# A transformer block on one core: the next item's z rows are made before attention, and the filler products of attention are dealt out in another order

**Profiler page.** One profiled execution on the slowest core, in us unless ns is written; L12 is line 12 of the kernel. 1 busy time (PEld: TensorE's weight loads), 2 busy tenths in 40 slices (PEclk: granted clock), 3 DMA queues, 4 the chain that ended last, 5 costly groups with the idle time before them and its releaser, 6 DMA issues.

```text
span 2944.1 us, 50698 instructions
## 1 busy us (share of the span) xinstructions
PE 2723.4 (93%) x20030; PEld 1499.8 (51%) x20030; DVE 1915.4 (65%) x3760; ACT 1427.0 (48%) x2339; POOL 639.1 (22%) x1310
## 2 busy tenths in 40 slices
PE   7959999999999999999999999999999999999989
PEld 5534555545555554545545455554545555455544
DVE  3584756758576684857658485775857567585762
ACT  3472554626355362644537264453735546273541
POOL 1141221303122030312304031130312213031220
PEclk9759999999999999999999999999999999999999
DMA  4212020121202012020111202011020200202000
GB/s 129 58 65 51 19 69 8 30 51 30 58 9 62 19 33 55 23 65 9 51 29 30 58 23 65 9 39 42 30 58 19 69 8 30 51 30 58 12 26 15
DMA packets 61309, 117.61 MB, mean 40 GB/s; under 512 B 19344, under 2 KB 19344, under 8 KB 60560
## 3 DMA queue, kind: packets, MB, share of 16 engines
q1 hardware_dynamic: 55392, 112.77, 14.3%
q10 hardware_dynamic: 5680, 1.60, 0.3%
HBM read 46.69 MB, written 16.78 MB: 22 GB/s over the span
## 4 chain that ended last, share of the span: by engine, by line
PE 70%; DVE 18%; issue 4%; POOL 4%; ACT 3%; ACTq 1%; DMA 0%; SPq 0%; POOLq 0%; DVEq 0%
PE dense L740 21%; PE dense L713 17%; PE dense L754 13%; DVE pt_lo L943 6%; PE score L795 4%; DVE rmax L1031 4%; PE trans L665 3%; ACT pt_hi L496 2%; PE dense L767 2%; PE value L817 2%; PE score L800 2%; DVE st L962 1%; POOL small L406 1%; PE trans L740 1%; PE trans L767 1%
## 5 line engine op out<-in xcount | busy, mean ns | idle before, releaser
L539 ACT ACTIVATE probs<-trans,small 128x512 f32<-128x512 f32 (+1 forms) x704 | 520.4, 739 | 367.6 <-PE trans L665 350.8
L754 PE MATMUL dense<-w_hi,g_all 128*128 128x512 f16 x2048 | 654.6, 384 | 44.9 <-DVE out_sb L1059 44.9
L943 DVE TENSOR_TENSOR pt_lo<-probs,pt_hi 128x512 f16<-128x512 f32 (+1 forms) x704 | 493.0, 700 | 145.1 <-ACT pt_hi L496 138.5
L1031 DVE TENSOR_REDUCE rmax<-score 128x1 f32<-128x384 f32 (+3 forms) x704 | 436.6, 633 | 51.7 <-PE score L800 51.4
L435 POOL TENSOR_SCALAR_AFFINE_SELECT probs<-probs 128x128 f32<-128x128 f32 (+2 forms) x704 | 274.1, 390 | 797.0 <-ACT probs L539 796.8
L529 ACT ACTIVATE probs<-dense,b,small 128x512 f32<-128x512 f32 x240 | 186.6, 777 | 488.4 <-PE dense L740 488.4
L496 ACT ACTIVATE pt_hi<-probs 128x512 f16<-128x512 f32 (+1 forms) x704 | 407.7, 579 | 19.0 <-POOL probs L435 17.6
L754 PE MATMUL dense<-w_lo,g_all 128*128 128x512 f16 x1024 | 394.5, 385 | 0.0
L740 PE MATMUL dense<-h_hi,w_hi 128*128 128x512 f16 x960 | 364.6, 380 | 1.4 <-DVE h_lo L932 1.4
L740 PE MATMUL dense<-h_lo,w_hi 128*128 128x512 f16 x960 | 364.5, 380 | 0.0
L740 PE MATMUL dense<-h_hi,w_lo 128*128 128x512 f16 x960 | 364.4, 380 | 0.0
(11 more groups left out here) (176 smaller groups left out, 4481.6 us busy)
## 6 DMA issues: line engine op xcount, KB each, us to landing
stacks<-g_all SPq DMA_DIRECT2D x384, 128.0 KB, 2.4
xn<-in_x SPq DMA_DIRECT2D x64, 256.0 KB, 2.9
out<-out_sb SPq DMA_DIRECT2D x64, 256.0 KB, 2.1
base<-in_x SPq DMA_DIRECT2D x60, 256.0 KB, 2.8
g_all<-in_L_cond_W SPq DMA_DIRECT2D x4, 2048.0 KB, 8.6
stacks<-max_rows SPq DMA_DIRECT2D x128, 4.0 KB, 1.7
base<-in_x ACTq DMA_DIRECT2D x2, 512.0 KB, 5.4
stacks<-in_L_cond_Wq SPq DMA_DIRECT2D x1, 1024.0 KB, 8.3
```

Source lines behind the costliest of these rows:

```text
L539: act.activation(probs[:, g % 3, 0:width], trans_ps[g % 2][:, 0:width], ACT.Exp, bias=log_p, scale=exp_scale).then_inc(exp_done, 1)
L754: mm = pe.matmul(ff_ps[:], gsrc[:, j, t * P:(t + 1) * P], wsrc[:, j], start=(n == 0), stop=(n == F_MMS - 1))
L943: dve.tensor_tensor(pt_lo[:, g % 3, 0:width], probs[:, g % 3, 0:width], pt_hi[:, g % 3, 0:width], ALU.subtract).then_inc(p_low, 1)
L1031: dve.tensor_reduce(rmax[:, qt % 2, j:j + heads, dt], ps, AX_X, ALU.max).then_inc(maxed, 1)
```

**Starting point.**

| quantity | value |
|---|---|
| median of 3 runs | 2944.22 us (2941.63 to 2946.18) |
| profiled execution, its own time | 2945.85 us |
| profiled execution, span | 2944.1 us |
| mean granted TensorE clock | 0.969 |
| busy: TensorE / VectorE / ScalarE / GpSimd | 2723.4 / 1915.4 / 1427.0 / 639.1 us |
| chain that ended last: TensorE / VectorE / issue / GpSimd | 70% / 18% / 4% / 4% |
| one middle item (projection at 1114.2 to the next at 1288.2) | 174.0 us, TensorE busy 164.68, VectorE 116.94 |
| z rows on VectorE in that item: statistics (x4) / norm (x4) | 2.7 us / 2.2 us |

**Task.**

```python
h = layernorm(x, gamma1, beta1)
Q, K, V = h @ Wq + bq, h @ Wk + bk, h @ Wv + bv          # 16 heads of 32
attn = softmax(where(causal, Q @ K.T / sqrt(32), -inf))
x1 = x + (attn @ V) @ Wo + bo
h2 = layernorm(x1, gamma2, beta2)
ff = gelu(h2 @ W1 + b1, approximate=False) @ W2 + b2      # 512 -> 2048 -> 512
out = x + gate * (x1 + ff - x)
```

**Patch.** The z rows leave the steps of attention. Tiles 0 and 1 get their statistics and norms during the projection, tiles 2 and 3 during the first feed-forward half, and all four are turned and split in the first feed-forward half, in a bank of the transposed scores (`trans_ps[0]`). The x loads move with them. For the first item, which has no feed-forward half ahead of its attention, the same sequence runs before its step 0. The fillers are now F tile 0, W tile 0, F tile 1, W tile 1 and so on, with 4 in each of the first seven steps and 5 in the other forty. One more score group is made in the first feed-forward half, the hand-over of the maxima of query tile 1 comes one step later, that of tile 2 one step earlier (in step 8), that of tile 3 in step 24. VectorE's eviction of an F tile comes first in its step.

```diff
-FEED_USES = [("S", g) for g in range(7)] + [("G", 0)] + [("S", g) for g in range(7, 12)]
+FEED_USES = [("S", g) for g in range(7)] + [("G", 0)] + [("S", g) for g in range(7, 13)]
 FEED_FROM = FJ - len(FEED_USES)
-STEP_USES = {0: [("S", 12), ("G", 1), ("S", 13)], 9: [("G", 2), ("S", 29)], 25: [("G", 3)]}
-STEP_USES.update({s: [("S", 12 + 2 * s), ("S", 13 + 2 * s)] for s in range(1, 8)})
-STEP_USES.update({s: [("S", 20 + s)] for s in range(8, 24) if s != 9})
+STEP_USES = {s: [("S", 13 + 2 * s), ("S", 14 + 2 * s)] for s in range(8)}
+STEP_USES.update({s: [("S", 21 + s)] for s in range(8, 23)})
+STEP_USES[1].insert(1, ("G", 1))
+STEP_USES[8].append(("G", 2))
+STEP_USES[24] = [("G", 3)]
...
-QUOTA = [5] * 8 + [4, 4, 4, 5] * 4 + [5] * 4 + [5, 5, 5, 6] * 4 + [5, 5, 6]
+QUOTA = [4] * 7 + [5] * 40
...
-W_AT = {11: 0, 24: 1, 37: 2}
...
-    FILLERS.append(_w[:_n] + _f[:QUOTA[_s] - _n])
...
+_jobs = [(kind, t, n) for t in range(TT) for kind, count in (("F", F_MMS), ("W", W_MMS if t < TT - 1 else 0))
+         for n in range(count)]
+FILLERS = [_jobs[sum(QUOTA[:s]):sum(QUOTA[:s + 1])] for s in range(STEPS)]
...
-NORMS = {("h2", 0): (16, 17, 19), ("z", 0): (20, 21, 22), ("z", 1): (26, 27, 28), ("h2", 1): (29, 30, 31),
-         ("z", 2): (32, 34, 35), ("z", 3): (39, 40, 41), ("h2", 2): (42, 43, 44)}
-ROW_ORDER = list(NORMS)
+NORMS = {("h2", 0): (16, 18, 20), ("h2", 1): (28, 30, 31), ("h2", 2): (40, 42, 44)}
+Z_TAIL_STATS, Z_TAIL_NORM = {6: 0, 8: 1}, {7: 0, 9: 1}
+Z_STATS, Z_NORM, Z_TURN = {4: 2, 9: 3}, {6: 2, 11: 3}, {0: 0, 3: 1, 8: 2, 13: 3}
+ROW_ORDER = [("z", t) for t in range(TT)] + list(NORMS)
...
@@ scalar engine: feed_1 @@
                 for j in range(FJ):
+                    if j in Z_TURN and not last_item:
+                        high(f + 1, ("z", Z_TURN[j]))
                     act.wait_ge(f1_filled, FJ * f + j + 1)
...
@@ tensor engine @@
+            def ahead(i, j, first):
+
+                if j >= FEED_FROM:
+                    score_use(i, j - FEED_FROM, first)
+                if j in Z_TURN:
+                    job = ("z", Z_TURN[j])
+                    pe.wait_ge(side_low, side(i, job))
+                    side_turn(i, job, trans_ps[0])
...
                 if first:
                     pe.wait_ge(half_read, 1)
-                    for u in range(len(FEED_USES)):
-                        score_use(i, u, first)
+                    for j in range(FJ):
+                        ahead(i, j, first)
...
@@ vector engine @@
                     if not first:
                         tail_step(i, j)
+                        z_rows(i, Z_TAIL_STATS.get(j), Z_TAIL_NORM.get(j))
...
+            def z_rows(i, stats, normed):
+
+                n = TT + 2 * TT * i + 1
+                if stats is not None:
+                    dve.wait_ge(x_in[stats % 2], 16 * (TT // 2 * i + stats // 2 + 1))
+                    row_statistics(n + stats, 0, xn[:, stats % 2])
+                if normed is not None:
+                    norm(n + normed, 0, xn[:, normed % 2], xn[:, normed % 2], z_ready)
+
+            def ahead(i, j):
+
+                if j >= FEED_FROM:
+                    score_read(i, j - FEED_FROM)
+                if j in Z_TURN:
+                    low(i, ("z", Z_TURN[j]))
...
                 for s in range(STEPS):
+                    if s in F_EVAC and not first:
+                        output_rows(i - 1, F_EVAC[s])
                     if 2 <= s <= NG + 1:
                         probs_low(i, s - 2)
                     for _ in STEP_USES.get(s, ()):
                         score_read(i, u)
                         u += 1
-                    if s in F_EVAC and not first:
-                        output_rows(i - 1, F_EVAC[s])
```

More of the change, by code:

```diff
@@ L79 @@
 F_MMS, W_MMS = 3 * FJ, 3 * DK
-QUOTA = [5] * 8 + [4, 4, 4, 5] * 4 + [5] * 4 + [5, 5, 5, 6] * 4 + [5, 5, 6]
+QUOTA = [4] * 7 + [5] * 40
 assert sum(QUOTA) == TT * F_MMS + (TT - 1) * W_MMS and len(QUOTA) == STEPS
-CTX_EVAC = {5: (0, 0), 6: (0, 1), 8: (0, 2), 11: (1, 0), 14: (1, 1), 16: (1, 2), 22: (2, 0), 28: (2, 1), 32: (2, 2),
+CTX_EVAC = {5: (0, 0), 6: (0, 1), 7: (0, 2), 11: (1, 0), 14: (1, 1), 16: (1, 2), 22: (2, 0), 28: (2, 1), 32: (2, 2),
             38: (3, 0), 44: (3, 1), STEPS: (3, 2)}
 assert all(s >= PART_LAST[part] + 4 for s, part in CTX_EVAC.items())
-CTX_AT = {0: 9, 1: 17, 2: 33}
-W_AT = {11: 0, 24: 1, 37: 2}
[L90 to L96, removed]
-    FILLERS.append(_w[:_n] + _f[:QUOTA[_s] - _n])
-    _w, _f = _w[_n:], _f[QUOTA[_s] - _n:]
-assert not _w and not _f
+CTX_AT = {0: 9, 1: 18, 2: 33}
+_jobs = [(kind, t, n) for t in range(TT) for kind, count in (("F", F_MMS), ("W", W_MMS if t < TT - 1 else 0))
+         for n in range(count)]
+FILLERS = [_jobs[sum(QUOTA[:s]):sum(QUOTA[:s + 1])] for s in range(STEPS)]
 def step_of(kind, t):
@@ L129 @@
 CTX_TURN = {t: s for s in range(STEPS) for kind, t in SIDE[s] if kind == "ctx"}
-W_START = {t: s for s, t in W_AT.items()}
+W_START = {t: min(s for s in _W_STEPS if any(x[:2] == ("W", t) for x in FILLERS[s])) for t in range(TT - 1)}
 assert all(f < w for f, w in zip(F_EVAC, W_EVAC))
@@ L142, with on_trans @@
 SPLIT_2 = {STAT_2 + 2 + n: k for n, k in enumerate(QUARTERS)}
-_ORDER = [("ctx", TT - 1), ("h2", TT - 1)] + [job for jobs in SIDE for job in jobs]
-FIRST_SIDE, LAST_SIDE = _ORDER[2], _ORDER[-1]
+_ORDER = [("ctx", TT - 1), ("h2", TT - 1)] + [("z", t) for t in range(TT)] + [job for jobs in SIDE for job in jobs]
+LAST_SIDE = _ORDER[-1]
+def on_trans(job):
+    return job[0] == "z" or job[1] == TT - 1
 def side(i, job):
@@ L306, in stack_parts, with load_x @@
                                          qk_parts[DH * j:DH * (j + 1), m, kind]).then_inc(stacked, 16)
-            def load_x(i, nxt, t):
+            def load_x(i, t):
                 before = side(i, ("z", t - 2)) if t >= 2 else side(i - 1, ("z", t + 2))
                 sp.wait_ge(side_filled, before + 1)
-                sp.dma_start(xn[:, t % 2], x_rows[nxt, t]).then_inc(x_in[t % 2], 16)
+                sp.dma_start(xn[:, t % 2], x_rows[min(i + 1, B - 1), t]).then_inc(x_in[t % 2], 16)
             def store_out(f, t):
@@ L328, in rows_out, with steps @@
                 sp.dma_start(base[:, t], x_rows[i, t]).then_inc(res_in[t % 2], 16)
-            def steps(i, nxt, first=False):
+            def steps(i, first=False):
+                load_x(i, 2)
+                load_x(i, 3)
+                if i + 1 < B:
+                    load_x(i + 1, 0)
                 guard_rows(i, 0)
+                if i + 1 < B:
+                    load_x(i + 1, 1)
                 for s in range(STEPS):
@@ L337, in steps @@
                         rows_out(i, F_EVAC[s])
-                    for job in SIDE[s]:
-                        if job in (("z", 0), ("z", 1)):
-                            load_x(i, nxt, job[1] + 2)
                     if first and s in W2_LOAD:
@@ L346, in steps, with iteration @@
                         sp.dma_start(w2_stage[:, rows], w2_rows[:, rows]).then_inc(w2_in[half], 16)
-            def iteration(i, nxt):
+            def iteration(i):
                 stack_parts(i)
-                load_x(i, nxt, 0)
-                load_x(i, nxt, 1)
-                steps(i, nxt)
+                steps(i)
                 rows_out(i, TT - 1)
@@ L368, in _ @@
             sp.dma_start(w1_stage[:, 0:DK // 2], w1_rows[:, 0:DK // 2]).then_inc(w1_in[0], 16)
[L369 to L372, removed]
+            steps(0, True)
+            for i in range(1, B):
+                iteration(i)
             for t in range(TT):
@@ L423, in split_max @@
                 pool.wait_ge(maxed, NU * i + USES.index(("S", LAST[qt])) + 1)
+                if n:
+                    pool.wait_ge(max_split, n)
                 pool.tensor_scalar(neg_max[:], row, -1.0 / GUARD_SCALE, None, ALU.mult).then_inc(max_high, 1)
@@ L450, in attention @@
                     pool.wait_ge(guard_set, 1)
+                for t in range(TT - 1):
+                    inverse_std(n + t + 1, 0)
                 split_max(i, 0)
-                split_max(i, 1)
+                inverse_std(n + TT, 0)
                 for s in range(STEPS):
@@ L488, in high @@
                 act.wait_ge(side_filled, side(i, job) + 1)
-                high_of(*job, trans_ps[0] if job[1] == TT - 1 and job[0] != "z" else side_ps)
+                high_of(*job, trans_ps[0] if on_trans(job) else side_ps)
             def probs_high(i, g):
@@ L522, in project, with feed_1 @@
                         square_1(j - DK)
-            def feed_1(f):
+            def feed_1(f, last_item=False):
                 for j in range(FJ):
+                    if j in Z_TURN and not last_item:
+                        high(f + 1, ("z", Z_TURN[j]))
                     act.wait_ge(f1_filled, FJ * f + j + 1)
@@ L633, in _ @@
             project(0, True)
+            for t in range(TT):
+                high(0, ("z", t))
             attention(0, True)
@@ L640, in _ @@
             high(B, ("h2", TT - 1))
-            feed_1(B - 1)
```

(33 more changed lines are left out.)

**Predicted.** TensorE works nearly all of a 174 us item, so only waits and lower-clock time could return: 1.0 + 2.8 + 1.0 + 0.3 + 0.5 - 1.2 = 4.4 us, times 15 is 66; 2944 - 66 + 6 = 2884 us, range 2852 to 2924.

**Effect.** Faster: a run takes 3.4% less time than it did.

| | before | after |
|---|---|---|
| median | 2944.1 us (2941.63 to 2946.18) | 2845.12 us (2842.49 to 2846.72) |
| ratio, 95% interval | | 0.9663 [0.9646, 0.9680] |
| span of the profiled execution | 2944.1 us | 2840.8 us |
| mean granted TensorE clock | 0.969 | 0.971 |
| busy: TensorE / VectorE | 2723.4 / 1915.4 us | 2709.1 / 1937.7 us |

A forecast was written before the change was run, and what follows sets the result against it.

The forecast's parts named there:

- VectorE is the engine that holds TensorE up, so the z move relieves it: Inside attention: VectorE's load delays TensorE; moving z rows frees 2.7 us for low halves and about 5 us for statistics and norms per item.
- wait for xn: In attention: TensorE's wait for the normalised xn goes along with the z rows, 1.0 us per item.
- wait for the eviction: Second feed-forward half: alternating with output products and evicting first removes each new tile's wait for the previous eviction, 2.8 us per item.
- waits for x, context rows, h_lo, z_lo: Of the wait for x (1.5 us) and smaller ones behind a late VectorE, 1 us per item goes.
- waits for the maxima: Head of attention: the 1.6 us wait mostly moves from score group 13 to group 15; 0.3 us per item gained.
- fewer fillers in the first seven steps: First seven steps of attention: only four products per step, with two maxima each, leave TensorE waiting for VectorE, some 1.2 us lost.
- granted clock: Stretch behind the maxima wait at the head of attention, clock 0.90: 0.5 us per item gained.
- The first item pays 6 us for the z rows: First item: no feed-forward work to hide the z rows behind, so it pays about 6 us, once.
- The strongest way to a slower kernel: First half: z turns stall gelu four times by 1 us; steps 0 to 8 add 3 us; 2968 us; chance of slower 0.08.

**Why the prediction was wrong.**

It forecast 2884 us (2852 to 2924) and the kernel took 2845 us. The direction was right, the size was not: 60 us forecast, 99 us measured.

**The main cause, and what it is worth.** TensorE was held up in attention by short trips to another engine and back, whose follower stood too close in TensorE's program or whose job stood behind others in VectorE's. It was not held up by VectorE's load. Each kernel on the way was timed beside the kernel before (ratios of times, and their difference in us of 2944):

| kernel | ratio | step |
|---|---|---|
| before | 1 | |
| VectorE's eviction of a second-half tile first in its step | 0.9855 | -43 us |
| and one more score group in the first half, maxima handed over later | 0.9811 | -13 us |
| and the z move | 0.9827 | +5 us, intervals overlap |
| and the new order and quotas of the fillers | 0.9745 | -24 us |
| and the new steps of h2 and the context: the kernel after | 0.9663 | -24 us |

The shares hold for this order; the later maxima, for one, are worth 29 us alone. The largest single part is the place of the eviction: with that edit alone on the kernel before, TensorE's wait for it fell from 44.9 to 15.2 us in all, and with the whole change to 2.5 us.

**"VectorE is the engine that holds TensorE up, so the z move relieves it."** Wrong, and this is the step that failed. I read it from a stretch in which VectorE was busy 12.90 of 15 us and TensorE lacked 2.3 us. Twelve idle VectorE reductions per item, some 8.2 us at 0.69 us each, put where the z work had been in the otherwise changed kernel, moved the ratio only from 0.9663 to 0.9693. The z move alone made the kernel slower, 2953.05 us, ratio 1.0031: it took away the waits for xn and z_lo (29.5 us), the waits for the eviction, x and pt_lo grew by 21.8 us, and the clock fell from 0.969 to 0.965. What the busy share hid is seen in the kernel before on both engines around one norm of x:

```profile
1243.03 0.68 DVE L962 BATCH_NORM_STATS2 st<-x 128x6 f32<-128x512 f32 x1
...
1243.85 0.66 DVE L943 TENSOR_TENSOR pt_lo<-probs,pt_hi 128x512 f16<-128x512 f32 x1
1245.22 0.55 DVE L970 TENSOR_SCALAR x<-x,mv,small 128x512 f32<-128x512 f32 x1 [0.71 <-POOL small L406]
```

```profile
1245.91 0.63 PE L648 MATMUL dense<-ident,x 128*128 128x128 f32 x4 [0.83 <-DVE x L970]
```

VectorE itself stands idle for 0.71 us, waiting for GpSimd's power, while TensorE waits 0.83 us for VectorE. This is latency, and work taken from VectorE elsewhere doesn't shorten it; a step more between statistics and norm, or norm and turn, hides it. With the old steps of h2 and the context put back alone the kernel took 2871.04 us, and the wait for x rose from 10.4 to 29.2 us.

**Where the sum went wrong.** It gave 4.4 us per item. A middle item of the traces went from 173.9 to about 166.5 us, 7.4 us:

| term, us per middle item | forecast | measured |
|---|---|---|
| wait for xn | 1.0 | 1.0 |
| wait for the eviction | 2.8 | 2.8 |
| waits for x, context rows, h_lo, z_lo | 1.0 | 2.7 |
| waits for the maxima | 0.3 | 0.1 |
| fewer fillers in the first seven steps | -1.2 | -0.2 |
| granted clock | 0.5 | 0.6 by the mean clock; 1.0 is what the rows above leave |

**"Of the wait for x and the smaller ones 1 us per item."** Mis-sized, and the largest missing term. The rows of the middle item had 1.5 + 1.0 + 0.3 + 0.4 = 3.2 us, of which 0.5 us are left; I took a third of it because I had no mechanism beyond VectorE's load. The new steps were part of the change, and I didn't price them: they are worth 24 us. With the first item these waits fell by 53.1 us in all.

**"Four products per step in the first seven steps leave TensorE waiting, -1.2 us per item."** Wrong, though one number looks like it: the wait for pt_lo grew by 20.1 us, 1.3 us for each of 15 items. But 29.9 of its 32.3 us lie in the first item; in a middle item it is 0.2 us, and the wait for the maxima is 1.6 us as before.

**"The eviction wait, 2.8 us per item, goes."** Right: 44.9 us became 2.5, 42.4 / 15 = 2.8 us per item. But I gave it to the alternation of second-half and output products; moving the eviction ahead already takes two thirds of it (to 15.2 us). I also gave it no clock: with the same edit alone the mean clock rose from 0.969 to 0.976.

**"The wait at the head of attention mostly moves; 0.3 us, and 0.5 us for the clock."** Right for the waits: rmax 28.0 to 29.8 us, max_cols 9.8 to 9.2. For the clock right as far as the mean clock tells, (0.031 x 2944.1 - 0.029 x 2840.8) / 15 = 0.6 us per item; TensorE's busy time in a middle item, 164.6 us before, is 164.1 us where the clock still falls and 162.8 us where it doesn't. It could have been more: with the old fillers and steps beside the other parts the clock at the head stays at 1.00 in every item.

**"The first item pays 6 us for the z rows."** Right in size: the second item begins 4.9 us later. The z move alone on the kernel before costs the first item 5.5 us, on top of the eviction first and the later maxima 10.8, and with everything else changed 5.3.

**The z move is not worthless in the end.** With everything else changed and z in attention (at steps that leave the output projection free) the kernel took 2897.44 us against 2845.12, with 27.2 us of waiting for xn and 26.6 for z_lo. Without z in attention there are steps free for the other turns. Its worth is in the places that it frees, and the other parts use them. That is my reading of the two prices, 53 us here and nothing in the table; no run frees the places alone.

**The strongest way to a slower kernel** was stalls of the gelu chain by the z turns. It did not occur: TensorE is busy 41.40 of 41.40 us in the first half of the middle item.

**What to carry to other kernels.**

A busy share of 86% (12.90 of 15 us) on the engine that is waited for does not show that its load is the limit: look at one such wait on both engines, and if the engine waited for was idle or had done a job of another chain first, reorder or space the jobs rather than unload it. Price every edit of a diff, also the small ones: two moved lines were worth 43 of 99 us here, and the large one, by itself, nothing. An edit that fills or frees places in a fixed order has no price of its own; its worth depends on what else uses them. And a wait summed over the whole kernel is not a wait per item until the first item has been taken out.

**What the runs showed of the hardware.**

Waits of a microsecond or two can cost more than themselves, because the granted clock can fall behind them. Here is the head of attention in two neighbouring items of the kernel after. In the first, two score products that follow each other start 0.43 us apart behind the waits, and the clock of the stretch is 0.88 (at the lower level, 1.2 GHz, from about 1156.1 to 1159.6 us):

```profile
1153.95 0.34 PE L813 MATMUL score<-stacks 96*128 96x384 f16 x1 [1.11 <-DVE rmax L1068]
...
1155.00 0.34 PE L813 MATMUL score<-stacks 96*128 96x384 f16 x1 [0.35 <-DVE rmax L1068]
...
1156.39 0.53 PE L813 MATMUL score<-stacks 96*128 96x384 f16 x1
...
1156.82 0.53 PE L813 MATMUL score<-stacks 96*128 96x384 f16 x1
```

In the next, behind the same two waits, they start 0.23 us apart, and the clock of the stretch is 1.00 (2.4 GHz throughout):

```profile
1320.93 0.34 PE L813 MATMUL score<-stacks 96*128 96x384 f16 x1 [1.11 <-DVE rmax L1068]
...
1321.98 0.34 PE L813 MATMUL score<-stacks 96*128 96x384 f16 x1 [0.35 <-DVE rmax L1068]
...
1323.30 0.33 PE L813 MATMUL score<-stacks 96*128 96x384 f16 x1
...
1323.53 0.33 PE L813 MATMUL score<-stacks 96*128 96x384 f16 x1
```

So the length of the waits alone doesn't decide it, nor does anything else that the traces show ahead of it: from 1090 us on to the fall, the instructions of all four engines stand as they do in the next item, 166.98 us later, to 0.01 us. Between kernels it is the same: waits of 0.58 and 1.63 us stand at the head of attention in the kernel with the z move alone and in the kernel before with the eviction first; in the first the clock falls there in 14 of 15 items, in the second in 2 of 15. The Trainium skill, "TensorE: Matmul & The Clock Gate", section "What's actually happening", says that a hardware monitor sets the clock by how busy TensorE has been recently, over a window that runs free of the kernel, so that the point where the clock switches depends on where in it the first product falls. That would fit two items that differ only in when they start, but no run here set that start by itself, and what decides between the two cases stays open.
